# Graph A's transposes and router moved ahead of graph B's gathers in a fused two-layer graph network kernel, with re-ordered instruction queues on four engines

### What is the reference?

```python
x = x + L0_gnn(layernorm(x), adj)     # relu([x, adj_norm @ x] @ W + bias)
x = x + L0_ffn(layernorm(x))          # 32 experts of width 32, the best one for each node
x = x + L1_gnn(layernorm(x), adj)     # attention: sigmoid(s1 + s2 + b) * adj, normalised, @ h
x = x + L1_ffn(layernorm(x))          # 8 experts of width 256, the two best, by softmax

def _L0_gnn_ref(x, adj, weight, bias):
    adj_norm = adj / (jnp.sum(adj, axis=-1, keepdims=True) + EPS)
    h_neigh = jnp.einsum('bnm,bmf->bnf', adj_norm, x)
    h = jnp.einsum('bnk,ko->bno', jnp.concatenate([x, h_neigh], axis=-1), weight) + bias
    return jax.nn.relu(h)

def _L0_ffn_ref(x, router_w, router_b, W1, b1, W2, b2):
    logits = xf @ router_w.T + router_b
    idx = jnp.argmax(logits, axis=-1)
    h = jax.nn.relu(jnp.einsum('nd,ndh->nh', xf, W1[idx]) + b1[idx])
    return jax.nn.relu(jnp.einsum('nh,nhd->nd', h, W2[idx]) + b2[idx])
```

### What does the change do?

All of it is order. No operation is changed and none is added; one warm-up product on TensorE (`keep_warm(1)`) is dropped. On TensorE `project_own(B)` comes ahead of A's second gather, the transpose `turn(1, A, 0)` behind that gather and `route0(A, 0)` ahead of B's first gather, and the transpose and router of A's second half stand among units 0 to 3. On VectorE `normed(1, A, 0)` comes ahead of A's second aggregation, `best_one(A, 0)` ahead of both of B's. The orders of the rest of TensorE's, ScalarE's, VectorE's and GpSimd's queues are other ones too, to the last units.

```diff
@@ -308,14 +308,14 @@
             bias_parts("b20", b20)
             inv_std(1, B, 0)
             bias_parts("b21", b21)
+            inv_std(2, A, 0)
             inv_std(1, B, 1)
-            inv_std(2, A, 0)
             inv_std(2, A, 1)
             inv_std(3, A, 0)
             inv_std(3, A, 1)
+            ratio(A)
             inv_std(2, B, 0)
             inv_std(2, B, 1)
-            ratio(A)
             inv_std(3, B, 0)
             inv_std(3, B, 1)
             ratio(B)
@@ -530,210 +530,209 @@
             gather0(A, 0)
             turn(0, B, 0)
             turn(0, B, 1)
+            project0(B, 0)
+            project_own(B)
             gather0(A, 1)
-            project0(B, 0)
+            turn(1, A, 0)
             project0(B, 1)
-            project_own(B)
+            route0(A, 0)
             gather0(B, 0)
-            turn(1, A, 0)
-            keep_warm(1)
-            route0(A, 0)
             gather0(B, 1)
             turn_choice0(A, 0)
             up_products(0)
+            turn(1, A, 1)
             take_out(0)
             up_products(1)
             take_out(1)
+            route0(A, 1)
+            up_products(2)
+            up_products(3)
+            take_out(2)
             down0(0)
-            up_products(2)
-            take_out(2)
-            up_products(3)
+            down0(1)
+            down0(2)
             take_out(3)
-            down0(1)
-            turn(1, A, 1)
-            down0(2)
+            score_weights()
             up_products(4)
-            route0(A, 1)
-            down0(3)
             take_out(4)
             up_products(5)
             take_out(5)
-            score_weights()
-            turn(1, B, 0)
+            down0(3)
+            turn_choice0(A, 1)
             up_products(6)
             take_out(6)
+            down0(4)
             up_products(7)
             take_out(7)
-            down0(4)
+            up_products(8)
             down0(5)
-            turn_choice0(A, 1)
-            up_products(8)
-            up_products(9)
             take_out(8)
             down0(6)
+            down0(7)
+            up_products(9)
+            up_products(10)
             take_out(9)
-            down0(7)
-            up_products(10)
             take_out(10)
+            down0(8)
+            turn(1, B, 0)
             up_products(11)
-            down0(8)
             take_out(11)
+            up_products(12)
             down0(9)
-            down0(10)
-            down0(11)
-            up_products(12)
             take_out(12)
             route0(B, 0)
             up_products(13)
             take_out(13)
             up_products(14)
+            take_out(14)
+            down0(10)
+            up_products(15)
+            down0(11)
             down0(12)
-            take_out(14)
-            up_products(15)
             take_out(15)
             down0(13)
             down0(14)
             down0(15)
             turn_choice0(B, 0)
+            turn(1, B, 1)
...
@@ -813,105 +812,105 @@
             neighbours(A, 0)
             neighbours(A, 1)
             whole(0, B, 0)
+            whole(0, B, 1)
             up0_rounded(0)
-            whole(0, B, 1)
             neighbours(B, 0)
+            whole(1, A, 0)
             neighbours(B, 1)
-            whole(1, A, 0)
+            up0_rounded(1)
             hi(1, A, 0)
             choice0(A, 0)
+            whole(1, A, 1)
             activate(0)
             activate(1)
-            up0_rounded(1)
+            hi(1, A, 1)
             activate(2)
             activate(3)
-            whole(1, A, 1)
             activate(4)
             activate(5)
-            whole(1, B, 0)
-            hi(1, A, 1)
+            choice0(A, 1)
             activate(6)
             up1_rounded(0)
             activate(7)
-            choice0(A, 1)
             activate(8)
-            hi(1, B, 0)
             activate(9)
             activate(10)
+            whole(1, B, 0)
             activate(11)
+            hi(1, B, 0)
             activate(12)
             activate(13)
             activate(14)
             activate(15)
             choice0(B, 0)
-            whole(2, A, 0)
+            whole(1, B, 1)
             activate(16)
             activate(17)
+            whole(2, A, 0)
+            whole(2, A, 1)
             activate(18)
-            whole(2, A, 1)
-            whole(1, B, 1)
...
@@ -1155,86 +1154,86 @@
             normed(0, A, 1)
             layer_stats(0, B, 0)
             layer_stats(0, B, 1)
+            own(A)
             normed(0, B, 0)
             normed(0, B, 1)
-            own(A)
             aggregated(A, 0)
             layer_stats(1, A, 0)
+            own(B)
+            normed(1, A, 0)
             aggregated(A, 1)
+            layer_stats(1, A, 1)
             up0_rest(0)
-            normed(1, A, 0)
-            own(B)
+            lo(1, A, 0)
+            best_one(A, 0)
+            normed(1, A, 1)
             aggregated(B, 0)
-            best_one(A, 0)
-            lo(1, A, 0)
-            layer_stats(1, A, 1)
             aggregated(B, 1)
-            normed(1, A, 1)
             up0_rest(1)
-            square_mask()
+            best_one(A, 1)
+            score_weights()
+            lo(1, A, 1)
             layer_stats(1, B, 0)
+            layer_stats(1, B, 1)
             normed(1, B, 0)
-            best_one(A, 1)
-            lo(1, A, 1)
-            lo(1, B, 0)
-            layer_stats(1, B, 1)
-            score_weights()
             after_ffn0(A, 0)
-            normed(1, B, 1)
             layer_stats(2, A, 0)
             normed(2, A, 0)
+            up1_rest(0)
             best_one(B, 0)
+            lo(1, B, 0)
+            normed(1, B, 1)
             after_ffn0(A, 1)
             layer_stats(2, A, 1)
             normed(2, A, 1)
+            best_one(B, 1)
             scores_of(A)
+            square_mask()
             hidden1(A)
             attention(A, 0)
             attention(A, 1)
...
-            attended_sums(B)
             attended(B, 0)
             layer_stats(3, B, 0)
             attended(B, 1)
             accumulate(A, 3)
             add_biases(A)
+            normed(3, B, 0)
             layer_stats(3, B, 1)
-            normed(3, B, 0)
             accumulate(A, 4)
             normed(3, B, 1)
             accumulate(A, 5)
@@ -1243,17 +1242,17 @@
             two_weights(B)
             lo(3, B, 0)
             lo(3, B, 1)
+            accumulate(A, 6)
             weight_parts(B)
             accumulate(B, 0)
+            accumulate(A, 7, range(0, HT))
             accumulate(B, 1)
             add_biases(B)
             accumulate(B, 2)
             accumulate(B, 3)
-            accumulate(A, 6)
-            accumulate(A, 7, range(0, HT))
+            accumulate(A, 7, range(HT, NT))
             accumulate(B, 4)
             accumulate(B, 5)
-            accumulate(A, 7, range(HT, NT))
             accumulate(B, 6)
             accumulate(B, 7, range(0, HT))
             accumulate(B, 7, range(HT, NT))
```

More of the change, by code:

```diff
@@ L597, in _ @@
             turn_choice0(B, 0)
-            turn(2, A, 0)
[L599 to L603, removed]
+            turn(1, B, 1)
+            up_products(16)
+            up_products(17)
+            take_out(16)
+            take_out(17)
+            turn(2, A, 0)
+            route0(B, 1)
             up_products(18)
-            take_out(18)
             down0(16)
             up_products(19)
+            turn(2, A, 1)
+            take_out(18)
             take_out(19)
-            turn(2, A, 1)
+            project1(A, 0)
+            project1(A, 1)
             up_products(20)
-            turn(1, B, 1)
-            project1(A, 1)
-            down0(17)
             take_out(20)
             first_score(A)
+            down0(17)
+            up_products(21)
+            take_out(21)
             down0(18)
             down0(19)
-            up_products(21)
-            route0(B, 1)
-            take_out(21)
             gather1(A, 0)
@@ L625, in _ @@
             up_products(22)
+            take_out(22)
             turn_choice0(B, 1)
             up_products(23)
-            take_out(22)
+            take_out(23)
             down0(20)
             down0(21)
-            take_out(23)
             down0(22)
@@ L634, in _ @@
             take_out(24)
+            down0(23)
             up_products(25)
             take_out(25)
-            down0(23)
+            down0(24)
             up_products(26)
             take_out(26)
+            down0(25)
             up_products(27)
-            down0(24)
+            turn(3, A, 0)
             take_out(27)
-            down0(25)
+            down0(26)
             up_products(28)
             take_out(28)
-            turn(3, A, 0)
-            down0(26)
             up_products(29)
@@ L652, in _ @@
             up_products(30)
+            up_products(31)
             take_out(30)
-            up_products(31)
+            route1(A)
             take_out(31)
```

(121 more changed lines are left out.)

### What did one profiled run look like?

How to read it: one execution, slowest core, us unless ns; L and a number is a source line. 1 busy time by engine, 2 the same in 40 slices (tenths; PEclk the granted TensorE clock), 3 DMA queues, 4 the chain that set the end, 5 groups by cost and what they waited for, 6 DMA issues and landing times.

```text
span 126.8 us, 2484 instructions; the slowest of 8 cores (125.7 to 126.8 us)
## 1 busy us (share of the span) xinstructions
PE 120.2 (95%) x906; PEld 107.3 (85%) x906; DVE 80.8 (64%) x340; ACT 62.0 (49%) x117; POOL 19.8 (16%) x41
## 2 busy tenths in 40 slices
PE   5999878999999999999999999999999999999990
PEld 2359767799999999999989989999899789988990
DVE  0586966988376629768885587788687005626572
ACT  4032312447644658246889399640543672447120
POOL 5242200387031200022205000010220000000000
PEclk9999999999999999999999999999999999999999
DMA  2989999810000000000000000000000000000012
GB/s 72 217 222 310 285 378 320 305 65 0 5 0 0 0 3 5 0 0 3 5 0 0 0 0 0 5 0 0 0 5 3 0 0 0 0 0 26 20 41 83
DMA packets 4571, 7.53 MB, mean 59 GB/s; under 512 B 464, under 2 KB 3792, under 8 KB 4304
## 3 DMA queue, kind: packets, MB, share of 16 engines
q1 hardware_dynamic: 4272, 7.12, 18.4%
q10 hardware_dynamic: 288, 0.26, 0.6%
HBM read 6.86 MB, written 0.52 MB: 58 GB/s over the span
## 4 chain that ended last, share of the span: by engine, by line
PE 81%; DMA 9%; SPq 4%; DVE 2%; issue 1%; ACT 1%; DVEq 0%; ACTq 0%
PE wide_a L451 11%; PE wide_b L451 10%; PE up L330 10%; PE up L332 9%; PE up L331 9%; DMA adj_b<-in_adj 9%; PE wide_a L435 6%; PE wide_b L435 6%; SPq L223 4%; PE wide_b L373 3%; PE up L424 3%; PE wide_a L495 3%; PE wide_b L495 3%; DVE xs_b L1110 2%; PE wide_a L478 1%
## 5 line engine op out<-in xcount | busy, mean ns | idle before, releaser
L788 ACT ACTIVATE hid<-up,later 128x256 f32<-128x256 f32 (+1 forms) x64 | 36.7, 580 | 33.1 <-PE up L332 23.6
L1110 DVE SCALAR_TENSOR_TENSOR xs_b<-wide_b,wsel_b,xs_b 128x128 f32<-128x128 f32 x30 | 8.5, 344 | 14.2 <-PE wide_b L451 14.2
L451 PE MATMUL wide_a<-raw_dn,hid 128*128 128x128 f32 x128 | 16.3, 276 | 0.0
L451 PEld LDWEIGHTS wide_a<-raw_dn,hid 128*128 128x128 f32 x128 | 15.5, 192 | 0.4
L451 PEld LDWEIGHTS wide_b<-raw_dn,hid 128*128 128x128 f32 x120 | 14.7, 191 | 0.8
L451 PE MATMUL wide_b<-raw_dn,hid 128*128 128x128 f32 x120 | 14.9, 276 | 0.0
L276 POOL TENSOR_TENSOR rstd_a<-var_a,half 128x2 f32<-128x2 f32 x8 | 5.6, 701 | 36.6 <-DVE var_a L948 36.5
L276 POOL TENSOR_TENSOR rstd_b<-var_b,half 128x2 f32<-128x2 f32 x8 | 5.9, 738 | 32.9 <-DVE var_b L948 32.9
L1110 DVE SCALAR_TENSOR_TENSOR xs_a<-wide_a,wsel_a,xs_a 128x128 f32<-128x128 f32 x32 | 9.1, 343 | 2.9 <-PE wide_a L451 2.9
L435 PE MATMUL wide_a<-raw_0dn,hid 128*128 128x128 f32 x64 | 9.2, 279 | 0.2 <-ACT hid L788 0.2
L435 PE MATMUL wide_b<-raw_0dn,hid 128*128 128x128 f32 x64 | 9.2, 276 | 0.0
(11 more groups left out here) (229 smaller groups left out, 253.0 us busy)
## 6 DMA issues: line engine op xcount, KB each, us to landing
adj_a<-in_adj SPq DMA_DIRECT2D x2, 512.0 KB, 8.1
adj_b<-in_adj SPq DMA_DIRECT2D x2, 512.0 KB, 11.3
raw_up<-in_w1up SPq DMA_DIRECT2D x1, 1024.0 KB, 14.9
raw_dn<-in_w1dn SPq DMA_DIRECT2D x1, 1024.0 KB, 16.3
raw_0up<-in_w0up SPq DMA_DIRECT2D x1, 512.0 KB, 10.4
raw_0dn<-in_w0dn SPq DMA_DIRECT2D x1, 512.0 KB, 12.9
later<-in_later SPq DMA_DIRECT2D x1, 471.0 KB, 12.3
consts<-in_consts SPq DMA_DIRECT2D x1, 288.0 KB, 10.8
```

Source lines behind the costliest of these rows:

```text
L451: return mm(summed_in(g, u // PER_E1, t), hid[:, n % HELD, at], raw_dn[:, u * D:(u + 1) * D], start=start, stop=stop, skip_group_check=True)
L788: act(hid[:, n % HELD, at], up[n % 2][:, at], func, bias=col(bias, u, u + 1)).then_inc(hid_ok, 1)
L1110: last = v.scalar_tensor_tensor(xs[g][:, t], summed_in(g, e, t), wsel[g][:, t, e:e + 1], xs[g][:, t], ALU.mult, ALU.add)
```

### How fast was the old version?

| | |
|---|---|
| time, median of 3 (lowest to highest) | 128.72 us (128.69 to 129.32) |
| the profiled execution, its own time | 128.73 us |
| span of its slowest core (all cores) | 126.8 us (125.7 to 126.8) |
| TensorE matmul busy | 120.2 us, 95% |
| VectorE busy | 80.8 us, 64% |
| ScalarE busy | 62.0 us, 49% |
| GpSimd busy | 19.8 us, 16% |
| the chain that ended last | TensorE 81%, DMA 9%, DMA issue 4%, VectorE 2% |

### What happened to the run time?

The kernel now needs 1.4% less time.

| | before | after |
|---|---|---|
| time, median | 128.72 us | 126.95 us (126.63 to 127.32) |
| span of the slowest core in the profiled execution (all cores) | 126.8 us (125.7 to 126.8) | 124.9 us (124.0 to 124.9) |
| TensorE matmul busy | 120.2 us | 118.7 us |

The ratio of the times is 0.9861, with a 95% interval of 0.9821 to 0.99: the change takes 1.8 us off. In some executions the cores of one die run slower; ratios leave such executions out, so a ratio can differ by some tenths of a per cent from the quotient of two medians.

A forecast was written before the change was run, and what follows sets the result against it. The prediction took TensorE to bound the kernel, with time to gain only before 25 us. Its terms, 1.35 + 0.55 = 1.9 us, took 128.72 to 126.8 us, 8 times in 10 between 126.1 and 128.0.

The forecast's parts named there:

- the forecast's two terms: On TensorE, 1.35 us gained at B's gathers and 0.55 us around the first down product, together 1.9 us.
- TensorE has slack only ahead of 25 us: TensorE is busy for 96.88 of 97 us from 25 to 122 us, so time can only come from before.
- The transpose and router of A's first half fit into the wait ahead of B's gathers: On TensorE before 17.75 us: with VectorE's normalisation about 1.2 us earlier, transpose, copy and router fit into the hole.
- The start of B's first gather is fixed by its adjacency: On TensorE, B's first gather starts at 17.75 us, when its adjacency has landed, after 0.90 us of idling.
- The term of 1.35 us for the front: B's second gather follows its first at about 19.65 instead of 20.99 us: 1.35 us gained, warm-up product included.
- The choice is ready when B's second gather ends: The choice of experts is made during B's gathers and should be ready when the second ends; no size given.
- The term of 0.55 us for the activation's wait: Ahead of the first down product, 24.10 to 24.81 us, moved-up work fills most of 0.7 us: 0.55 us gained.
- The strongest way to be slower: VectorE's aggregations of B or second weight remainder come late, or waits open in the middle: 129.5 us; slower, chance 0.05.
- the second gain: The 0.55 us expected from filling the stretch without a product ahead of the first down product, 24.10 to 24.81 us.

The follow-up runs named there:

- front alone: The kernel before with the change's order only up to B's gathers, TensorE's queue behind them as before: 127.68 us, ratio 0.9929.

### Why was the prediction right in its total and wrong in its shares?

The measured time, 126.95 us against 128.72, is 0.15 us from the 126.8 forecast. The main cause is that TensorE, which bounds the kernel, waits far less between A's first gather and the second block's first gather: on the median core its idle time there fell from 1.30 to 0.38 us, and on the slowest core of before it was 2.12 us. The stretch itself went from 37.50 to 36.15 us (11.91 + 25.59, and 11.17 + 24.98), with the same products in it but one warm-up. The rest of the time comes from the slowest core, below. That the forecast's two terms add up to the measured gain is partly luck: the first was too large for the median core and too small for the slowest, and the second was worked out from a wait that was a third of the size assumed. Point by point:

- **TensorE has slack only ahead of 25 us.** Nearly right. Before, it was busy for 96.88 of the 97 us behind 25, and the end did move with the front. But 0.11 us of waiting in front of A's attention gather, at about 48 us, went as well, and another 0.11 us behind it, where TensorE showed hardly any idle time (0.02 us).
- **The transpose and router of A's first half fit into the wait ahead of B's gathers, because VectorE normalises early.** They can go there, but they take more than the wait: B's first gather starts a median 0.9 us later behind A's first gather than before, and the part from it to the choice is 1.65 us shorter. Both engines' steps are needed. With TensorE's placement undone and VectorE's order kept, the kernel took 128.98 us, the time of before. With the normalisation put back behind the second aggregation and TensorE's order kept, TensorE idled for 3.67 us and the kernel took 133.39 us.
- **The start of B's first gather is fixed by its adjacency.** Wrong. The forecast took 17.75 us from the slowest core of before, where TensorE waited 0.90 us for that transfer. On the others the wait was 0.26 to 0.94 us. After, TensorE comes to that gather with work of its own at 17.35 to 18.26 us, on no core waiting for the adjacency.
- **The term of 1.35 us for the front.** Mis-sized, as it was read from one core. From A's first gather to the transposed choice the median core gained 0.74 us and the slowest of before 1.75 us. Those eight cores took 11.60 to 12.92 us, depending on the landing of B's adjacency; after, all took 11.09 to 11.21. The time is that of the slowest core, so taking away a wait of uneven length is worth more than its median. Averaged over 26 executions of the kernel before and 5 of the kernel after, the span of the slowest core fell by 1.9 us (126.9 to 125.0) and that of the median core by 1.6 (126.2 to 124.6). With this front alone the kernel took 127.68 us, ratio 0.9929.
- **The choice is ready when B's second gather ends.** Right, with 0.2 us to spare: VectorE wrote it at 21.71 and TensorE transposed it at 21.89. With one aggregation of B (1.5 us) and the wait for its gather ahead of it, TensorE idled for 2.0 us and the kernel took 131.77 us.
- **The term of 0.55 us for the activation's wait, from the transpose and router of A's second half and two more units.** The size is near (0.61 us up to the attention gather, 0.11 behind it), the step isn't. It rests on a misreading: the chain that ended last runs over ScalarE's activation from 24.10 to 24.81, and so shows 0.7 us without a product; TensorE itself ran products of the first units meanwhile and idled only 0.24 us before its first down product. With just these products drawn forward and the later units in their old order, the kernel took 127.83 us: the wait at the first down product was gone, and 0.28 us for an activation and 0.21 to 0.47 us for B's normalised rows had come up instead. Moving B's transpose back by five units took the second away, opened another of 0.2 to 0.3 us for VectorE's rounding remainder of A's second half, and left 127.84 us. Between the choice and the attention gather TensorE idled for 0.51 us with the front alone, 0.39 us with the first units too and 0.26 us with B's transpose moved as well (medians of the cores); with the whole new order it is 0.01 us. The forecast gave that order no value; set against the kernel with only the front and the first units re-ordered, it is worth 0.76 us between the choice and the last eight products (99.85 against 99.09).
- **The strongest way to be slower**, waits for VectorE and ScalarE in the middle, was the right risk. It is what eats the second gain when the rest keeps its old order, 0.7 us of it, not the 2.7 us that would have turned the sign. Late steps of VectorE in the front cost more: 4.8 us with the choice behind an aggregation, where the granted clock also fell to half for some microseconds on six of the eight cores.

What stays open is which of the later moves carry the 0.76 us. The two tried places show only that one hole filled opens the next, and one of the holes comes from how the two lists were joined. Only 0.38 of the 0.76 us is idle time of TensorE (0.39 against 0.01 us up to the attention gather); the other half is shorter busy time of the same products, and why it is shorter isn't shown. Whether the dropped warm-up product would have cost anything by itself wasn't tried.

### What carries over to other kernels?

When the bounding engine is gapless but for an early stretch, list its waits there on every core, not on the slowest alone, and fill the wait for a transfer with work that another engine can be made to release earlier. The order has to change on both engines: with TensorE's step alone undone nothing of the gain was left (128.98 us), and with a VectorE step undone the kernel was 4.8 or 6.4 us slower than with the whole change (131.77 and 133.39 us against 126.95). Work drawn forward takes time from what the other engines did next, so the consumers of that work may have to move back as well: here the gap reappeared a few microseconds later. Moving one consumer closed its own gap, opened another and gained nothing (127.84 us against 127.83). Check a wait that the profile names against the code, too, when the instruction waits for several things, and read the length of a wait from the engine's own timeline and not from the chain that ended last.

### What did the runs show of the hardware?

A wait of 2 us on TensorE can cost more than twice its length: with 2.0 to 2.3 us of it the kernel was 4.8 us slower. After 2.0 us of idling the granted clock of the slowest core was 0.50, that is 1.2 GHz instead of 2.4, from about 23.9 to 30.6 us, with TensorE busy all through; a stretch of 25.0 us took 28.2. On two of the eight cores a wait as long (2.0 to 2.1 us) left the clock at 1.00. After 3.67 us of idling the mean clock was below 1 on all eight cores (0.974 or 0.987). In the profiled execution of the kernel before, with waits of 0.94 us and shorter behind A's first gather, the mean clock was 0.998 to 1.000 on all cores. But in six of its 31 executions beside the experiments one core had a lower mean clock, 0.986 or 0.987 in four and 0.974 in two, with a span of 127.0 to 130.0 us against some 126. These were not profiled, so what TensorE did before is open; shorter waits than 2 us aren't shown to be safe.

The Trainium skill, page "TensorE: Matmul & The Clock Gate", section "What's actually happening", says that the gate has two states, half and full rate, set by how busy the engine has lately been, and that it doesn't start anew with a kernel. These runs agree: a window of the profile that lies wholly in the slow stretch has 0.50, one wholly outside it 1.00, and equally long waits hit some cores and spare others.
